# New orders of the engines in the route stage of an attention and mixture-of-experts kernel

**Profile.** One profiled execution on the slowest core, in us unless ns is written; L12 is line 12 of the kernel. 1 busy time (PEld: TensorE's weight loads), 2 busy tenths in 40 slices (PEclk: granted clock), 3 DMA queues, 4 the chain that ended last, 5 costly groups with the idle time before them and its releaser, 6 DMA issues.

```text
span 1843.0 us, 34813 instructions
## 1 busy us (share of the span) xinstructions
PE 1569.6 (85%) x12086; PEld 1176.8 (64%) x12086; DVE 1254.5 (68%) x3122; ACT 1042.0 (57%) x2242; POOL 577.5 (31%) x760
## 2 busy tenths in 40 slices
PE   5758641288999999998999999989999999999996
PEld 3324431277898988897988898855555555555553
DVE  6746545271466675756575757688888888898985
ACT  2435220022655555554554555388888888888873
POOL 1342336451111101111111111033354654536556
PEclk9878765589999999999999999999999999999998
DMA  6463436687799999899999987999989999998991
GB/s 215 166 192 117 145 108 200 199 187 265 248 336 339 322 326 369 284 329 399 381 366 348 357 295 253 329 300 332 297 276 313 310 285 326 289 328 288 298 315 46
DMA packets 216528, 510.49 MB, mean 277 GB/s; under 512 B 27457, under 2 KB 74049, under 8 KB 211873
## 3 DMA queue, kind: packets, MB, share of 16 engines
q1 hardware_dynamic: 191392, 410.53, 68.7%
q0 software_dynamic: 23808, 93.54, 14.4%
q10 hardware_dynamic: 1152, 4.19, 0.6%
HBM read 435.11 MB, written 195.82 MB: 342 GB/s over the span
## 4 chain that ended last, share of the span: by engine, by line
PE 57%; DVE 7%; DMA 6%; ACT 5%; issue 5%; SPq 1%; another core or an unknown queue 0%; POOLq 0%; DVEq 0%; ACTq 0%; POOL 0%
PE up L1072 12%; PE dn L1084 11%; PE rl L1052 11%; PE pt L1468 10%; PE cx L1481 5%; PE sc L1460 5%; DMA scratch_rel<-rel_out 3%; DVE rel_out L1000 3%; DVE probsT L1353 2%; ACT square L1310 2%; DMA rows<-scratch_sorted 2%; PE wo_ps L1503 1%; DMA late_by_head<-scratch_parts 1%; PE wo_ps L1506 1%; ACT probsT L1317 1%
## 5 line engine op out<-in xcount | busy, mean ns | idle before, releaser
L1000 DVE TENSOR_TENSOR rel_out<-rl,square 128x1024 f32<-128x1024 f32 x256 | 402.4, 1574 | 233.5 <-PE rl L1052 205.8
L977 ACT COPY square<-rl 128x1024 f32<-128x1024 f32 x256 | 259.3, 1016 | 276.6 <-DVE rel_out L1000 192.8
L1310 ACT ACTIVATE square<-square,row_least 128x512 f32<-128x512 f32 x512 | 365.6, 717 | 24.4 <-DVE row_least L1345 23.7
L1345 DVE CUSTOM_DVE_ANT_1 square<-sc,square 128x512 f32<-128x512 f32 x512 | 338.6, 686 | 57.5 <-issue 54.0
L1468 PE MATMUL pt<-ident,square 128*128 128x128 f32 x2048 | 322.6, 281 | 35.8 <-ACT probsT L1317 29.2
L1468 PEld LDWEIGHTS pt<-ident,square 128*128 128x128 f32 x2048 | 249.5, 145 | 119.2 <-DVE probsT L1353 36.1
L1072 PE MATMUL up<-rowsT,w_b 128*128 128x128 f32 x2272 | 315.4, 286 | 8.8 <-DVE rowsT L1006 7.0
L1084 PE MATMUL dn<-w_b,hid 128*128 128x256 f32 x1136 | 298.2, 391 | 0.0
L1072 PEld LDWEIGHTS up<-rowsT,w_b 128*128 128x128 f32 x2272 | 282.6, 197 | 10.9 <-DVE rowsT L1006 10.4
L986 ACT ACTIVATE hid<-up,w_b 128x128 f32<-128x128 f32 x568 | 162.4, 371 | 139.3 <-PE up L1072 139.2
L1460 PE MATMUL sc<-late_by_head 96*128 96x512 bf16 x512 | 203.5, 398 | 9.3 <-DVE row_least L1345 7.2
(11 more groups left out here) (197 smaller groups left out, 1684.5 us busy)
## 6 DMA issues: line engine op xcount, KB each, us to landing
scratch_rel<-rel_out SPq DMA_DIRECT2D x256, 512.0 KB, 5.1
square<-scratch_rel SPq DMA_DIRECT2D x256, 512.0 KB
w_b<-in_w POOLq DMA_DIRECT2D x71, 1152.0 KB
w_b<-in_w POOLq DMA_DIRECT2D x71, 1028.0 KB
krows_sb<-scratch_stack SPq DMA_DIRECT2D x128, 192.0 KB, 4.6
krows_sb<-scratch_stack SPq DMA_DIRECT2D x128, 128.0 KB, 4.7
scratch_parts<-part SPq DMA_DIRECT2D x96, 128.0 KB
late_by_head<-scratch_parts SPq DMA_DIRECT2D x64, 192.0 KB
```

What stands on the lines that cost most here:

```text
L977: nc.scalar.copy(dst, src).then_inc(s_kc, 1)
L1000: nc.vector.tensor_tensor(out[n % SRING][:], rl[r][:].rearrange("p a (b s) -> p (a b) s", s=TILE), square(tile)[:, u * UN:(u + 1) * UN], A ...
L1310: nc.scalar.activation(sm[j][:, i], sm[j][:, i], ACT.Exp, bias=least[:, j, i:i + 1], scale=-1.0, accum_out=es[:, g // 2 % 2, i, 2 * j + g ...
L1345: nc.vector.tensor_tensor_reduce(sm[j][:, i].rearrange("p (c s) -> p c s", c=LT), sc[i % 2][:].rearrange("p (c s) -> p c s", c=LT), rq[j][ ...
```

**Starting point.**

- time, median of 3: 1834.99 us (1833.85 to 1835.48)
- profiled execution: 1844.55 us, span 1843.0 us
- PE busy: 1569.6 us (85%)
- DVE busy: 1254.5 us (68%)
- ACT busy: 1042.0 us (57%)
- POOL busy: 577.5 us (31%)
- mean granted clock of TensorE: 0.926

**Reference program.**

```python
x = hidden_states                                  # (8, 512, 256), float32
xn = layernorm(x)
s = attention(xn)                                  # 16 heads of 16, relative position terms, then a layer norm
# the mixture of experts, on xn:
n = layer_norm(xn, g1, be1)
x1 = xn + n + (n @ mix_w + mix_b)
flat = layer_norm(x1, g2, be2).reshape(-1, 256)    # 4096 tokens
probs = softmax(flat @ router_w)                   # 8 experts
topw, topi = top_k(probs, 2)
combine = sum(one_hot(topi, 8) * topw[..., None], axis=1)
h = silu(einsum('td,edf->tef', flat, w1) + b1)     # F = 1024
y = einsum('tef,efd->ted', h, w2) + b2
out = x1 + einsum('te,ted->td', combine, y).reshape(8, 512, 256)
return x + s * silu(out)
```

**Modification.**

`z` gets a third buffer. DVE's `normalized` is split into `statistics` (moments and root) and `applied` (writes z). DVE's, ACT's and TensorE's orders are new. ACT repacks batches 0, 1, 2, 3, 5 and 7, in halves of 8 heads; DVE repacks 4 and 6, behind the last placement. The scatters of each pair count on a semaphore of their own. The clears of the rows behind each expert's last one are issued by the sync engine, and the wait for the stores of the stack moves to the last stage, ahead of its loads from the stack.

```diff
@@ -109,7 +109,8 @@
 
 PAIR = 2 * ST
 PRING = 3
-ZRING = 2
+ZRING = 3
+BY_ACT, BY_DVE = (0, 1, 2, 3, 5, 7), (4, 6)
 
 
 def project(nc, t, keep):
...
 
         def repack_done(eng, b):
-            eng.wait_ge((s_ba, s_bd)[b % 2], b // 2 + 1)
-
-        def repacked(b):
-
-            return by_row[:, :, b * H:(b + 1) * H], by_head[b % 2][:].rearrange("k h l -> k l h")
+            if b in BY_ACT:
+                eng.wait_ge(s_ba, 2 * BY_ACT.index(b) + 2)
+            else:
+                eng.wait_ge(s_bd, BY_DVE.index(b) + 1)
+
+        def repacked(b, h, n):
+
+            return by_row[:, :, b * H + h:b * H + h + n], by_head[b % 2][:, h:h + n].rearrange("k h l -> k l h")
 
         @block.sync
         def _(sp):
@@ -466,20 +470,21 @@
                     repack_done(sp, b - 2)
                 src = t["parts"].rearrange("q d h s -> (q d) h s")[:, b * H:(b + 1) * H, 0:2 * TILE]
                 sp.dma_start(by_head[b % 2][:], src).then_inc(s_bh[b % 2], 16)
+            sp.wait_ge(s_void, 1)
+            for e in range(NE):
+                row = sp.value_load(void[0:1, e:e + 1], min_val=0, max_val=NE * CAP - TB)
+                for i in range(TB // P):
+                    sp.dma_start(t["sorted"][bass.ds(row + i * P, P)], blank[:]).then_inc(s_clear, 16)
             for b in range(B - 2, B):
                 repack_done(sp, b)
             for i in range(2):
                 dst = t["stack"][i].rearrange("q d l h -> (q d) l h")
                 sp.dma_start(dst, by_row[:, i * TILE:(i + 1) * TILE]).then_inc(s_bs, 16)
-            sp.wait_ge(s_bs, 16 * 2)
+            sp.wait_ge(s_clear, 16 * NE * (TB // P))
 
...
@@ -504,25 +509,26 @@
                 for i in range(p * PAIR, (p + 1) * PAIR):
                     for k in range(TOPK):
                         pool.indirect_dma_start(t["sorted"], bass.IndirectOffsetOnAxis(slots[:, k, i:i + 1], 0),
-                                                z[p % ZRING][:, i % PAIR], None, bounds_check=NE * CAP - 1, oob_is_err=False).then_inc(s_sc, 16)
-            pool.wait_ge(s_void, 1)
-            for e in range(NE):
-                row = pool.value_load(void[0:1, e:e + 1], min_val=0, max_val=NE * CAP - TB)
-                clear(row)
+                                                z[p % ZRING][:, i % PAIR], None, bounds_check=NE * CAP - 1, oob_is_err=False).then_inc(s_sc[p], 16)
             pool.wait_ge(s_x1, 16 * B)
-            pool.wait_ge(s_sc, 16 * TOPK * NT)
-            pool.wait_ge(s_fill, 16 * (NE * (TB // P) + 1))
+            for p in range(B // 2):
+                pool.wait_ge(s_sc[p], 16 * TOPK * PAIR)
+            pool.wait_ge(s_fill, 16)
...
@@ -536,34 +542,53 @@
                 act.wait_ge(s_sh, p + 1)
                 nc.scalar.activation(pr[:], pr[:], ACT.Exp).then_inc(s_ex, 1)
 
-            def repack(b):
+            def repack(b, half):
                 act.wait_ge(s_bh[b % 2], 16 * (b // 2 + 1))
-                nc.scalar.copy(*repacked(b)).then_inc(s_ba, 1)
-
-            take_v(0)
-            take_v(1)
-            repack(0)
-            take_v(2)
-            take_v(3)
+                nc.scalar.copy(*repacked(b, half * (H // 2), H // 2)).then_inc(s_ba, 1)
+
+            take_all(0)
+            repack(0, 0)
+            take_all(1)
+            repack(0, 1)
+            take_all(2)
+            repack(1, 0)
+            take_all(3)
+            repack(1, 1)
             take_turned(0)
+            take_v(4, 0)
+            take_v(4, 1)
             take_turned(1)
-            repack(2)
-            take_v(4)
+            take_v(4, 2)
+            take_v(4, 3)
+            take_v(5, 0)
+            take_v(5, 1)
             exponents(0)
+            take_v(5, 2)
+            take_v(5, 3)
+            repack(2, 0)
             take_turned(2)
+            take_v(6, 0)
+            take_v(6, 1)
             take_turned(3)
-            take_v(5)
-            take_v(6)
-            repack(4)
+            take_v(6, 2)
+            take_v(6, 3)
+            take_v(7, 0)
+            take_v(7, 1)
             exponents(1)
+            take_v(7, 2)
+            take_v(7, 3)
+            repack(2, 1)
             take_turned(4)
             take_turned(5)
-            take_v(7)
-            repack(6)
+            repack(3, 0)
             exponents(2)
             take_turned(6)
             take_turned(7)
             exponents(3)
+            repack(3, 1)
+            for b in BY_ACT[4:]:
+                for half in range(2):
+                    repack(b, half)
             for i in range(2):
                 act.wait_ge(s_vs[i], 16 * B // 2)
 
@@ -584,7 +609,7 @@
                     nc.vector.scalar_tensor_tensor(xn[:, n], vm[i][:, E:2 * E], rms2[:, n:n + 1], xn[:, n],
                                                    ALU.mult, ALU.add).then_inc(s_x2, 1)
 
-            def normalized(p):
+            def statistics(p):
                 own = xn[:, p * PAIR:(p + 1) * PAIR]
                 dve.wait_ge(s_x2, (p + 1) * PAIR)
                 for i in range(PAIR):
@@ -596,7 +621,11 @@
                 arg, a, y = (work[:, i] for i in range(3))
                 then(nc.vector.tensor_scalar(arg, mv[:, :, 1], EPS_LN, None, ALU.add))
                 root(nc, v, arg, a, y)
-                after(dve, s_sc, 16 * TOPK * PAIR * (p - ZRING + 1))
+
+            def applied(p):
+                own, y = xn[:, p * PAIR:(p + 1) * PAIR], work[:, 2]
+                if p >= ZRING:
+                    dve.wait_ge(s_sc[p - ZRING], 16 * TOPK * PAIR)
                 for i in range(PAIR):
                     nc.vector.tensor_scalar(z[p % ZRING][:, i], own[:, i], mv[:, i, 0:1], y[:, i:i + 1],
                                             ALU.subtract, ALU.mult).then_inc(s_z, 1)
...
@@ -700,53 +729,57 @@
             dve.wait_ge(s_one, 1)
             residual(0)
             residual(1)
-            normalized(0)
+            statistics(0)
             residual(2)
+            applied(0)
             residual(3)
-            normalized(1)
-            repack(1)
+            statistics(1)
+            residual(4)
+            applied(1)
             shift(0)
             choose(0)
-            residual(4)
+            residual(5)
             place_pair(0)
-            residual(5)
-            normalized(2)
-            repack(3)
+            statistics(2)
+            residual(6)
+            applied(2)
             shift(1)
             choose(1)
-            residual(6)
+            residual(7)
             place_pair(1)
-            residual(7)
-            normalized(3)
-            repack(5)
+            statistics(3)
+            applied(3)
             shift(2)
             choose(2)
             place_pair(2)
-            repack(7)
             shift(3)
             choose(3)
             place_pair(3)
+            repack(BY_DVE[0])
             finish()
+            for b in BY_DVE[1:]:
+                repack(b)
 
         @block.tensor
         def _(pe):
-            def v_and_mix(b):
-                for i in range(ST):
-                    n = b * ST + i
-                    after(pe, s_va, n - ST + 1)
-                    after(pe, s_x2, n - ST + 1)
-                    for k in range(KC):
-                        last = nc.tensor.matmul(vm[i][:], xnT[:, b, k, i * P:(i + 1) * P], wvm[:, k],
-                                                start=(k == 0), stop=(k == KC - 1))
-                    last.then_inc(s_vm, 1)
-
-            def logits(b):
+            def v_and_mix(b, i):
+                n = b * ST + i
+                after(pe, s_va, n - ST + 1)
+                after(pe, s_x2, n - ST + 1)
+                for k in range(KC):
+                    last = nc.tensor.matmul(vm[i][:], xnT[:, b, k, i * P:(i + 1) * P], wvm[:, k],
+                                            start=(k == 0), stop=(k == KC - 1))
+                last.then_inc(s_vm, 1)
+
+            def turn(b):
                 pe.wait_ge(s_z, (b + 1) * ST)
                 after(pe, s_za, b * KC)
                 for k in range(KC):
                     for i in range(ST):
                         last = nc.tensor.transpose(turned[k][:, i * P:(i + 1) * P], z[b // 2 % ZRING][:, b % 2 * ST + i, k * P:(k + 1) * P], ident[:])
                     last.then_inc(s_tz, 1)
+
+            def logits(b):
                 pe.wait_ge(s_za, (b + 1) * KC)
                 if b % 2 == 0:
                     after(pe, s_sh, b // 2)
@@ -755,6 +788,13 @@
                         last = nc.tensor.matmul(lg[:, b % 2 * ST + i], zT[:, k, i * P:(i + 1) * P], rw[:, k],
                                                 start=(k == 0), stop=(k == KC - 1))
                 last.then_inc(s_lg, 1)
+
+            def pair_beside(p, b):
+                for half in range(2):
+                    turn(2 * p + half)
+                    for i in range(2 * half, 2 * half + 2):
+                        v_and_mix(b, i)
+                    logits(2 * p + half)
 
             def counts(p):
```

(66 more changed lines are left out.)

**Outcome.** The kernel now needs 1.7% less time.

| | before | after |
|---|---|---|
| time, median | 1835.24 us (4 runs) | 1802.13 us (4 runs, 1798.14 to 1807.85) |
| ratio | | 0.9825 (95% interval 0.9802 to 0.9847) |
| span of the profiled execution | 1843.0 us | 1800.4 us |
| POOL's scatters, first start to last end | 195.5 to 329.4 us | 190.8 to 287.5 us |
| first load of the last stage (sync engine) | 345.9 us | 313.7 us |

The kernel became 33 us faster, less than forecast.

A forecast was written before the change was run, and what follows sets the result against it. GpSimd's scatters bound the stage: from 185 us, 82 of scatters, 3 of x1 stores, 6 idle and twice 4 end at 284. Stage end near 286 instead of 346 saves 60, less 5: 1835 - 55 = 1780 us, between 1767 and 1797.

The forecast's parts named there:

- What sets the stage's end: Stage between the v and mix products and the first expert block: ends with GpSimd's 64 scatters, 82 us for all.
- The walk through the new orders: New orders with old durations: slots 0 at 184 us instead of 194.5, slots 1 at 206, slots 2 at 233.
- The hole ahead of pair 2: In GpSimd's scatter stream: 6 us idle waiting for slots 2.
- The two scatters that DVE's late repacks would hold: In GpSimd's stream: DVE's two late repacks each hold a scatter, costing twice 4 us.
- the last rows land 1.5 later: At the stage's end: scatters end at 284 us, last rows land 1.5 later, stage ends near 286 instead of 346.
- The second part of that step: After the last scatter: the clears' 8 us and their landing leave the path, so the stage ends near 286.
- The clears themselves: Clears run on the sync queue beside GpSimd's scatters, so their 8 us and their landing leave the path.
- the 5 us set aside for the stores in the last stage: Stack stores, formerly out at 289 us, fall on the experts' first loads: 5 us taken off the 60 gained.
- Everything later should move rigidly: All after this stage only shifts earlier with it: 1835 - 55 = 1780 us.
- The slower case: Late stack stores and loads on the sync queue delay expert blocks and relative products over 60 us: about 1845; chance 0.03.

**Why the prediction was right in its mechanism and wrong in its size.**

The prediction said: 1780 us, 1767 to 1797. Measured were 1802 us, a gain of 33 and not 55 us.

**What sets the stage's end: right.** The stage ends with GpSimd's 64 indirect DMAs, 1.28 us apart, and its two holes of 23 us were what could be won. This is the main cause of the measured gain: their stream ends at 287.5 us and not at 329.4, 42 us earlier, because the slots of pairs 1 and 2 are ready while GpSimd is still busy or 4.4 us after. Neither part does it by itself. A third z buffer in the old orders brings 17 us (1817.9; 15 by the ratio); the new orders and the moved clears with two buffers bring 7 (1828.6; 8 by the ratio), as DVE then waits 14.4 and 16.2 us for scatters to land and the time from the last scatter to the next stage grows from 16.5 to 26.1 us; both bring 33.

**The walk through the new orders: right within 6 us, and within 4 at its end.** The first slots were forecast for 184 and the stream's start for 185; it started at 190.8, of which 3.0 us are that the first product of the stage came at 129.2 and not at 126.2, before anything changed. The hole ahead of pair 2 was forecast as 6 us and was 4.4. The two scatters that DVE's late repacks would hold took 5.04 and 5.08 us, where 0.97 is usual: 8.2 us more, as forecast. The stream's end was forecast for 284 and was 287.5. The Trainium skill, SBUF — State Buffer, section "SBUF: two separate sides", says that GpSimd can't write the descriptors of its DMAs while a copy of DVE holds the port pair that the two share; the traces agree, since every repack of DVE (4.7 to 5.1 us each) that meets the stream stretches one scatter, by 3.7 to 4.9 us.

**The step that failed: "the last rows land 1.5 later".** That term, with the stage's end right behind it near 286, was read from waits in the middle of the old stream, when the stores of the stack were not under way. In the changed kernel the stage ends 26.2 us after the last scatter. 18 of them are the stores of the stack, 6 MB issued 18 us before the stream's end: scatters beside them take 15 to 17 us to land and the last one 20.5, and with the stores held back until all had landed the tail was 8.1 us. Before, the stores stood 40 us ahead of the stream's end. It is the new orders that brought the two together, by putting the last repacks, for which the stores wait, behind the last slots, and not the shorter stream: with a third buffer alone the stream is 14 us shorter and the stores keep their 41 us, and with the new orders on two buffers the stream is 23 us longer than the change's and they still come 18 us ahead of its end. The prediction saw these stores move, but charged them to the stage after, with 5 us. There they cost nothing that the trace shows, having landed at 303 us, ahead of its start at 313.7. The Trainium skill, DMA: Bandwidth & Descriptors, section "Queues, rings and completion order", says that each DMA engine takes turns between its queues packet by packet; the traces agree so far as the scatters keep landing while the stores run, only late: one issued at 274 us landed 16 us later, and the stores at 303.

**The second part of that step: the fixed cost of changing stages.** The 8.6 us between the issue of the last clear (337.3) and the next stage's first load (345.9) were taken for the landing of the clears, and left the path with them. Most of it stays: in the kernel with the stores held back, 6.6 us pass between the known landing of all scatters and the next stage's first load, with no clears behind the scatters, and in the changed kernel 6.7 between the last scatter's landing at 307.0 and that load. The clears themselves, forecast to free 8 us of issue and their landing, cost 4.5 us by the profile when put back on GpSimd (the kernel then took 1806.7 us), which the timed runs can't tell from nothing.

The sum, redone with what was measured: 42 us of stream, less the tail's growth from 16.5 to 26.2, makes 32.2 us, against 33 in the time. Against the forecast, the stage ended 28 us late: 3.5 in the stream, 18 in the landing of the last rows, 6.7 in the change of stages. The time was only 22 us off, as the 5 us set aside for the stores in the last stage were not needed there; that one wrong term made up for part of another was luck. "Everything later should move rigidly" held: the last stage took 1486.7 us, and 1484.5 to 1488.2 in the three other kernels that leave it undisturbed.

**The other side.** The slower case was to come from stack stores and loads on the sync queue that hold up the experts. It did not happen, but the mechanism exists: with the stores issued at the stage's end, the first load behind them on that queue took 41 us, TensorE stood 17 us for rows that DVE had queued behind its repacks, and the last stage grew by 32 us.

**What to carry to other kernels.**

A stage's end is not the last issue of its last producer but the landing of its last bytes, so before pricing a shorter stream, look which large transfers the new order sets ahead of its end, and what releases them. Here the last repack released them; an order that makes it earlier, or the stores in parts, was not tried. A deeper ring and a new order can each be held by the same wait and need each other: price them together, and test them apart. Moving a large store to where it disturbs one queue less may put it ahead of a load on its own queue; follow what waits in order behind that load.

**What the runs showed of the hardware.**

- A row scatter issued beside 6 MB of stores took 15 to 17 us to land, and at most 20.5, and with the stores held back 2.4 us in the median and 9.9 at most, though the two are issued by different engines on different queues.
- A load of 768 KB behind these stores on the same queue landed after 41 us, where in the changed kernel it took 6.0 us. On another queue, a load issued 4 us after it took 14.2 us and not 7.8.
- In the kernel after, the granted clock of TensorE was 1.00 from 180 to 205 us, while TensorE was busy for nearly all of it (23.7 of 25 us), 0.88 from 205 to 210, when TensorE was busy for 2.3 of the 5 us, and 0.50, its lower level of 1.2 GHz, from there to the end of the stage. The same transposes took 1.07 us at 193 and 1.95 from 215 us on, and the same logits 1.85 us at 197 and 3.58 from 212 us on, so that the late logits of pairs 2 and 3 were made at half speed; in the kernel before they took 3.58 us as well.
